# Degree sums of an adjacency stream: five transfers summed by TensorE instead of three in blocks two and three

**Profile.** The page is one execution under the profiler, slowest core; times in us unless marked ns, Lnnn a source line. Parts: engine busy times, 40 slices in busy tenths (PEclk is TensorE's granted clock), DMA queues, the critical chain, the costliest instruction groups (busy, mean ns, idle before and its releaser), DMA issues.

```text
span 119.2 us, 1821 instructions; the slowest of 8 cores (116.3 to 119.2 us)
## 1 busy us (share of the span) xinstructions
PE 83.5 (70%) x778; PEld 41.8 (35%) x778; DVE 71.3 (60%) x95; ACT 12.1 (10%) x23; POOL 1.3 (1%) x13
## 2 busy tenths in 40 slices
PE   0000003999999999776666786998489967998891
PEld 0000002124223322112111433754244956987770
DVE  0000758968959689999987067559540197037852
ACT  4000271130040320000000030000002000000000
POOL 4000000000000000000000000000000000000000
PEclk9999999999999999999999999999999999999999
DMA  3988999999999999999999999999999999999300
GB/s 88 267 266 272 327 338 313 355 319 346 338 335 322 355 341 344 322 355 352 346 333 341 344 344 324 357 335 346 338 344 330 346 352 306 315 282 312 131 18 11
DMA packets 6343, 36.09 MB, mean 303 GB/s; under 512 B 960, under 2 KB 1728, under 8 KB 2496
## 3 DMA queue, kind: packets, MB, share of 16 engines
q1 hardware_dynamic: 6192, 35.92, 90.9%
q10 hardware_dynamic: 144, 0.07, 0.2%
HBM read 35.72 MB, written 0.26 MB: 302 GB/s over the span
## 4 chain that ended last, share of the span: by engine, by line
DMA 58%; DVE 25%; PE 5%; ACT 4%; issue 3%; SPq 2%; DVEq 0%
DMA ring<-adj 48%; DMA x_sb<-x 10%; DVE h L262 4%; DVE acc L303 4%; DVE neg_mean L260 4%; PE agg L368 4%; DVE var L270 4%; DVE h L282 3%; ACT sq L205 3%; SPq L170 1%; PE quarters L385 1%; DVE rstd L277 1%; ACT std L210 1%; DVE corr L280 1%; DVE neg_mean L261 1%
## 5 line engine op out<-in xcount | busy, mean ns | idle before, releaser
L368 PE MATMUL agg<-ring,h 128*64 128x128 f32 (+2 forms) x512 | 62.0, 386 | 11.0 <-DMA ring<-adj 10.9
L368 PEld LDWEIGHTS agg<-ring,h 128*64 128x64 f32 x512 | 30.8, 137 | 43.3 <-issue 21.4
L303 DVE TENSOR_TENSOR acc<-acc,ring 128x2048 f32<-128x2048 f32 (+4 forms) x17 | 32.2, 1892 | 6.4 <-DMA ring<-adj 5.3
L303 DVE TENSOR_TENSOR acc<-ring 128x2048 f32<-128x2048 f32 (+1 forms) x4 | 8.6, 2157 | 12.0 <-DMA ring<-adj 12.0
L414 PE MATMUL h_tr<-ident,h 128*128 128x128 f32 x4 | 1.1, 428 | 19.7 <-DVE h L282 19.7
L385 PE MATMUL quarters<-ring,ones 128*32 128x512 f32 (+2 forms) x142 | 12.5, 454 | 0.9 <-DMA ring<-adj 0.9
L260 DVE TENSOR_REDUCE neg_mean<-x_sb 128x16 f32<-128x1024 f32 (+1 forms) x5 | 5.0, 998 | 12.5 <-DMA x_sb<-x 12.5
L233 ACT COPY quarters_sb<-quarters 128x128 f32<-128x128 f32 (+2 forms) x4 | 1.5, 372 | 66.3 <-PE quarters L385 66.3
L414 PEld LDWEIGHTS h_tr<-ident,h 128*128 128x128 f32 x4 | 0.7, 218 | 19.7 <-issue 19.7
L205 ACT ACTIVATE sq<-h 128x1024 f32<-128x1024 f32 (+1 forms) x5 | 4.4, 886 | 26.2 <-DVE h L262 26.2
L270 DVE TENSOR_REDUCE var<-sq 128x16 f32<-128x1024 f32 (+1 forms) x5 | 5.0, 1003 | 3.4 <-ACT sq L205 3.4
(11 more groups left out here) (31 smaller groups left out, 19.6 us busy)
## 6 DMA issues: line engine op xcount, KB each, us to landing
ring<-adj SPq DMA_DIRECT2D x29, 1024.0 KB, 28.7
x_sb<-x SPq DMA_DIRECT2D x1, 2048.0 KB, 11.7
ring<-adj SPq DMA_DIRECT2D x1, 768.0 KB, 34.1
ring<-adj SPq DMA_DIRECT2D x1, 576.0 KB, 33.4
ring<-adj SPq DMA_DIRECT2D x2, 256.0 KB, 23.3
ring<-adj SPq DMA_DIRECT2D x1, 448.0 KB, 31.2
ring<-adj SPq DMA_DIRECT2D x1, 320.0 KB, 29.7
ring<-adj SPq DMA_DIRECT2D x2, 128.0 KB, 16.0
```

Of the source, the lines that this page charges most:

```text
L303: nc.vector.tensor_tensor(acc[b][:, 0:width(i)], so_far, loaded(i), ALU.add).then_inc(loads_added, upto - counted[0])
L368: last = nc.tensor.matmul(agg[b][half * D:(half + 1) * D, 0:W], h[:, tile * D:(tile + 1) * D], loaded(i)[:, t * W:(t + 1) * W], start=(til ...
```

**Old kernel.**

| | before |
|---|---|
| time, median of 3 runs (lowest to highest) | 120.45 us (120.25 to 121.4) |
| the profiled execution's own time | 121.15 us |
| its span on the slowest core | 119.2 us (eight cores: 116.3 to 119.2) |
| TensorE matmul busy | 83.5 us (70%) |
| VectorE busy | 71.3 us (60%) |
| ScalarE busy | 12.1 us (10%) |
| read from HBM, over the span | 35.72 MB, 302 GB/s read and written |
| chain of waits, share that is DMA / VectorE / TensorE | 58% / 25% / 5% |

**Computes.**

```python
h = jnp.maximum(_layernorm(x, axis=-1), 0.0)          # x: 8192 x 64
deg = jnp.sum(adj, axis=1, keepdims=True)             # adj: 8192 x 8192, float32
nb_agg = adj @ h / jnp.maximum(deg, 1.0)
out = jnp.concatenate([h, nb_agg], axis=1) @ W.T      # W: 64 x 128
return x + jax.nn.relu(out)
```

**Patch.** The sets of transfers that VectorE adds (`ADDED`) and the steps of TensorE's degree sums (`DEGREES`) change for b = 1 and b = 2; everything else is as it was. For b = 1, TensorE sums transfers 1, 3 and 6 itself (before: 3 and 7) and VectorE adds five transfers instead of six; for b = 2 TensorE sums 1 and 3 (before: 3) and VectorE adds two instead of three. The running sum of each of the two blocks is multiplied with ones ahead of the wait for the first transfer of the block behind it, (2, 0) and (3, 0), where before it stood ahead of the wait for the block's own last transfer, (1, 7) and (2, 3).

```diff
 ADDED = tuple((0, k) for k in (5, 6, 7, 9, 10, 12, 13, 14, 15)) \
-    + tuple((1, k) for k in (0, 1, 2, 4, 5, 6)) \
-    + tuple((2, k) for k in (0, 1, 2)) \
+    + tuple((1, k) for k in (0, 2, 4, 5, 7)) \
+    + tuple((2, k) for k in (0, 2)) \
     + tuple((3, k) for k in (0, 1, 2, 3, 4, 5, 6))
 DEGREES = (
     [((0, k), "load", k, 0, 4) for k in (0, 1, 2, 3, 4, 8, 11)] + [((1, 1), "sum", 15, 0, 4)],
-    [((1, 3), "load", 3, 0, 8), ((1, 7), "sum", 6, 0, 8), ((1, 7), "load", 7, 0, 8)],
-    [((2, 3), "sum", 2, 0, 16), ((2, 3), "load", 3, 0, 16)],
+    [((1, 1), "load", 1, 0, 8), ((1, 3), "load", 3, 0, 8), ((1, 6), "load", 6, 0, 8), ((2, 0), "sum", 7, 0, 8)],
+    [((2, 1), "load", 1, 0, 16), ((2, 3), "load", 3, 0, 16), ((3, 0), "sum", 2, 0, 16)],
     [((3, 0), "load", 0, 12, 16), ((3, 2), "sum", 1, 9, 12), ((3, 4), "sum", 3, 5, 9),
```

**Outcome.** Run time went up by 1.2%.

The changed kernel takes 121.61 us (median of 6 runs, 121.12 to 122.9), the kernel before 120.35 us (median of 6, 119.95 to 121.4). The ratio is 1.0119, 95% interval 1.0081 to 1.0157: slower by 1.2%, about 1.4 us (the medians alone differ by 1.26 us). A run more than 1.5% above the fastest of its kernel counts as disturbed and is left out of every ratio in this document. The profiled execution took 121.12 us; its longest spans are 119.2 us, on cores 3 and 5.

What follows compares the result with a forecast made beforehand. The prediction took the transfers to bound the kernel where the change acts. The last block's lateness of about 0.9 us, less 0.68 us of recovered waits, left 0.2 us: 120.45 + 0.2 = 120.7 us, between 119.8 and 121.7.

Steps and rivals of the forecast that it cites:

- The transfers stayed the limit: Between 90 and 100 us the transfers bound the kernel: DMA engines busy 0.99 of the time at 331 GB/s.
- Fewer additions on VectorE: Two VectorE additions of 2.28 us each go; a gain could come only at the end, behind the last large transfers.
- The added column sums: Two more direct column sums on TensorE, one per block, 1.08 us each, falling between transfers about 3 us apart.
- slots given back later: Last two transfers wait for an addition ending at 100.6 us, not 97.2; some ten queued ahead should keep the queue filled.
- the last block's start late: Block three's running sum and copy, now behind its last transfer, delay block four's start (104.52 us) about 0.9, at most 1.4.
- 0.68 us of waits: TensorE's waits in the last block, 0.25 us at 109.53 and 0.43 us at 112.12, expected to be recovered.
- 0.2 us left: Likeliest delay remaining at the kernel's end, judged no change that counts: 120.45 + 0.2 = 120.7 us.
- The way from the landing to the last block's start: From block three's last transfer, landed by 101.6 us: 1.0 + 2.0 + 1.0 + 0.4 us, giving 105.9 us.
- the 0.72 us: Wait for VectorE in which block three's running sum (1.08 us) was said to stand, ahead of its last transfer.
- The copy's 0.37 us: ScalarE copy after block three's running sum, some 0.37 us, needed before the next block's column sums may use the bank.
- The way to slower that it named: Last block starts 1.4 us late, VectorE's block-three finish pushes the last five additions: 121.9 us; slower by over 1%: 0.18.

**Why the prediction was wrong.**

The forecast was no change, 120.7 us (119.8 to 121.7). The median of 121.61 us lies just within the range, but the kernel is slower by 1.2%, beyond the interval of the measurement.

- **What held.** The transfers stayed the limit up to the last block: the DMA engines were busy 1.00 of the time between 90 and 100 us, at 332 GB/s. Fewer additions on VectorE bought nothing. The added column sums, and slots given back later, cost little if anything: with all of that kept, and only block three's running sum put back ahead of its last transfer, the ratio to the kernel before was 1.0027 (0.9988 to 1.0065).
- **The main cause.** That running sum was moved behind the last transfer of block three. Before, TensorE took it in the wait for that transfer; now 1.0 us of sum and 0.48 us of waiting for ScalarE's copy follow the landing, and from there to the end TensorE has almost nothing to wait for, so the delay reaches the end. Moving that one step in the kernel before, and nothing else, gave 121.73 us, ratio 1.0104 (1.0053 to 1.0156).
- **The step that failed.** The prediction saw this move, put the last block's start late by about 0.9 us, at most 1.4, and took back 0.68 us of waits that the trace showed behind it: 0.2 us left. The failed step is this difference, the lateness less the waits won back. Both terms were mis-sized. On two cores where the transfer released TensorE at the same moment (101.23 and 101.24 us), one with the sum put back and one with the full change, the last block began 1.25 us later and the end came 0.80 us later: 0.45 us was recovered, not 0.68. The way from the landing to the last block's start was added up well: 4.4 us, against 4.46 us measured (from 101.6 us that is 106.0 us, not 105.9). The 0.9 us came from guessing when the transfer had landed, which that trace hid behind the sum; the 0.72 us named as the wait that held the sum were a wait for VectorE ahead of it. The 0.68 us came from one core of one execution. The copy's 0.37 us was a mean over several shapes: the copy in question took 0.27 us and cost TensorE 0.48 us, so that the total came out right is partly luck. In the changed kernel no core had a named wait left to recover anything with, and five of eight needed the same 15.4 us from the landing.
- **What was not in the sum.** Without the sum TensorE stands idle longer ahead of the transfer. On one 119.2 us core of the profiled execution it waited 2.42 us there, then worked at a granted clock of 0.50 (1.2 GHz), and lost 1.6 us. The Trainium skill, page "TensorE: Matmul & The Clock Gate", section "What's actually happening", says that an idle array is throttled to half its clock and that activity releases it. The trace of this core agrees as to the two levels, with 1.00 from 90 to 100 us and 0.50 between 101 and 104 us, behind the wait. The other 119.2 us core kept full clock, and so did the two cores whose ends lie 0.80 us apart, so the lateness costs time without a low clock. If cores with a low mean clock are left out, the slowest core's span averages 119.35 us over the six runs against 118.5 us before, and 119.9 us with them: by this estimate the clock adds some 0.5 us. With matmuls that only filled this wait the loss was still 0.8% (ratio 1.0079, 1.0040 to 1.0119), but the filler brought losses of its own, so the clock's share is not settled.
- **The way to slower that it named** was this very lateness: the last block a full 1.4 us late and nothing won back, at 121.9 us. VectorE's additions of the last block did follow the late start without a wait, as feared. That the time came close to 121.9 us is partly chance: on the two cores compared only 0.80 us came through, and the rest of the 1.4 us is not shown to be lateness.

**What to carry to other kernels.**

Work that stands in a wait for a transfer costs nothing there as long as it fits, and it is not cheap to move, however idle the engine looks on average: the running sum fitted the wait for the block's own last transfer, while behind that transfer TensorE sets the end. Cost a moved step from the moment at which the last input lands to the end of the kernel, on the core whose input lands last, and take back waits only if that core has them. And look at every core: the waits read on the slowest core of one execution (0.68 us) were not there on the cores that set the time of the next. If a step has a hop through another engine behind it (here a copy of 0.27 us that cost 0.48 us), the hop moves with it.

**What the runs showed of the hardware.**

The granted clock fell late in the kernel, with TensorE at work, behind a wait for a transfer. In the changed kernel a wait of 2.42 us was followed by a clock of 0.50 from 101 to 104 us, and with only the running sum moved a wait of 2.21 us by 0.50 between 103 and 105 us. The kernel before shows it too: on its core 1 waits of 1.37 and 0.99 us with the running sum of 1.08 us between them were followed by a clock of 0.50 between 100.5 and 102.5 us and column sums of 1.93 instead of 1.08 us. Other cores waited 1.99 and 2.05 us in the same place and kept full clock, so the length of the one wait does not decide it. What does is not shown.
